# In-place gating of expert rows in a PSUM bank, in a macaron block of mixture-of-experts, windowed attention and mixture-of-experts

## The chip, the cores and the metric

The kernel runs on one core of a Trainium2 chip. The metric is the device time of one execution in microseconds; of three runs before the change the median is 1537.24 us (1536.88 to 1542.01). The engines are called PE (TensorE, matrix products), DVE (VectorE), ACT (ScalarE), POOL (GpSimd) and SP (which issues the DMAs).

## The reference, cut to what matters

The input is 16 blocks of 512 tokens with 256 features. Each block goes through three residual steps: half of a feed-forward layer on the normalised input, windowed attention (16 heads, window 64), and half of the same feed-forward layer again. The feed-forward layer has a shared expert and 8 routed experts with 128 hidden units each, and all nine are computed for all tokens:

```python
shared = silu(X @ sW1 + sb1) @ sW2 + sb2
activation = sqrt(softplus(logits))          # logits = X @ routing_W.T + expert_bias
top_vals, top_idx = top_k(activation, 2)
combine = sum(one_hot(top_idx, 8) * top_vals[..., None], axis=-2)
hdn = silu(einsum('nd,edh->enh', Xf, rW1) + rb1)
y = einsum('enh,ehd->end', hdn, rW2) + rb2
routed = einsum('ne,end->nd', combine, y)
x = x + 0.5 * (shared + routed)
```

The kernel writes silu(h) as h/2 * (1 + tanh(h/2)), and puts the gate of a token (combine) onto the hidden row ahead of the second layer.

## The kernel before, in words

**Passes.** A pass is one feed-forward layer of one block: p is the first of a block, q the second, so there are 32 passes of nine experts, 288 experts in all, counted by g = 9 * pass + expert. Between p and q of a block stands its attention. Several blocks are worked on at once: p of a later block, attention of the next and q of an earlier one are interleaved.

**An expert.** PE makes the first layer transposed (hidden units on partitions, 512 tokens along a row) into one bank of the PSUM tile gb (step H, six matmuls: high and low parts of two 128-row halves). ACT takes tanh of the bank with half the bias, into tt (step t, line 805). DVE then makes a: (h + bias) * gate from the bank into the SBUF buffer ag (step a, line 1021; line 1014 for the shared expert, which has no gate). DVE makes g: (tt + 1) * ag, in place in ag (step g, line 1027). ACT rounds ag to its high part gh (step gh, line 790), POOL subtracts it for the low part gl (step gl, line 687), and PE multiplies both with the second layer's weights into yb (step Y). There are two buffers each of tt, ag, gh and gl: ag may be overwritten when POOL has made gl of two experts ago, and line 1009 makes a wait for that.

**The banks.** gb has three banks, handed round in PE's order to every step that needs one: the first layers (H), the transposes of the normalised rows (X, and aX for attention), the routing logits (L), the transposed gates (C), and attention's Q, V and O products. So a bank's next user is the third user on. Ahead of its first matmul, take_bank (line 1059) waits until the bank's previous user has been read: for an H that is a's semaphore f_a (line 1078). Short matmuls named Zg, which keep PE at work, wait in the same way.

**Attention.** Scores of one window (step S, line 1152) go to the PSUM tile sb_, DVE takes their mask and row maximum (step mx, line 949) and frees sb_ by that, ACT takes exp, DVE the reciprocal of the sum (ri), POOL multiplies (pn), and PE transposes (P, line 1161).

**The order.** Each engine's steps stand in a list written out by hand in ORDER, HEAD and TAIL (a step name with the block or an offset to it; ORDER is repeated for each block, HEAD and TAIL stand ahead and behind). Each engine works through its list strictly in order, and semaphores hold a step until its inputs are there. In DVE's list a and g of an expert mostly have other steps between them (in 165 of 288 cases), for instance `pa4-4 mx5-5 pg4-4`.

**SP.** The gates of an expert are spread over the partitions by a DMA into one of four buffers (tile gate), which starts when an earlier a has read that buffer.

Of the kernel before, what the change touches and what calls it, by code (L numbers as in the profile page):

```python
# [86 lines left out]
pN1=0 Wl1s=0 Wlrw=0 pxl0=0 pxl1=0 Wl1r=0 pLr=0 pLq=0 pR1=0 pa0=0 pg0=0 pR2=0 Wl2s=0 Wl2r=0 Wl1t=0 pa1=0
pa2=0 pg1=0 pg2=0 pN1=1 Wb=0 pa3=0 Wl2t=0 pg3=0 pa4=0 Wlvo=0 pg4=0 pa5=0 Wlqk=0 pg5=0 pa6=0 pg6=0 pa7=0
pg7=0 pa8=0 pxl0=1 pg8=0 pxl1=1 pa0=1 pg0=1 pT=0 aN1=0 pLr=1 pLq=1 pR1=1 pN1=2 axl0=0 axl1=0 pR2=1 ql00=0
ql01=0 vl0=0 vl1=0 pa1=1 pa2=1 pg1=1 pg2=1 ql10=0 pa3=1 pa4=1 pg3=1 pg4=1 ql11=0 pa5=1 pg5=1 mx0=0 mx1=0  # L90
ri0=0 pa6=1 pg6=1 ri1=0 mx2=0 mx3=0 ri2=0 pa7=1 pa8=1 pg7=1 pg8=1 mx4=0 ri3=0 pxl0=2 pxl1=2 mx5=0 ri4=0
ri5=0 mx6=0 pLr=2 mx7=0 pLq=2 ri6=0 ri7=0 pa0=2 pT=1 mx8=0 pg0=2 aN1=1 mx9=0 ri8=0 pR1=2 ri9=0 mx10=0 mx11=0
pR2=2 axl0=1 axl1=1 ctl0=0 ri10=0 ri11=0 ql00=1 mx12=0 ql01=1 ri12=0 mx13=0 pa1=2 ri13=0 pg1=2 mx14=0 ri14=0
mx15=0 pa2=2 ql10=1 pg2=2 ri15=0 ql11=1 vl0=1 pa3=2 pg3=2 pa4=2 pg4=2 mx0=1 ctl1=0 mx1=1 ri0=1 vl1=1 ri1=1
aR0=0 pa5=2 mx2=1 pg5=2 aR1=0 qN1=0 ri2=1 pa6=2 pN1=3 pg6=2 mx3=1 ri3=1 mx4=1 pa7=2 pa8=2 pg7=2 pg8=2 ri4=1
mx5=1 qxl0=0 qxl1=0 mx6=1 ri5=1 qLr=0 ri6=1 mx7=1 qLq=0 qR1=0 ri7=1 mx8=1 pT=2 qa0=0 qR2=0 aN1=2 ri8=1 mx9=1
# [86 lines left out]
qT=9 ri0=11 mx1=11 ctl1=10 ri1=11 vl1=11 mx2=11 aR0=10 mx3=11 ri2=11 mx4=11 ri3=11 pa1=12 pg1=12 aR1=10
pa2=12 qN1=10 pg2=12 pa3=12 pN1=13 pg3=12 pa4=12 mx5=11 pg4=12 ri4=11 mx6=11 pa5=12 ri5=11 pg5=12 qxl0=10
ri6=11 pa6=12 qxl1=10 pg6=12 mx7=11 qLr=10 qLq=10 qR1=10 pa7=12 ri7=11 pg7=12 mx8=11 pa8=12 qR2=10 pg8=12
mx9=11 ri8=11 qa0=10 qg0=10 mx10=11 ri9=11 pT=12 aN1=12 ri10=11 mx11=11 ctl0=11 qa1=10 qa2=10 qg1=10 qg2=10
pxl0=13 ri11=11 mx12=11 pxl1=13 qa3=10 qg3=10 mx13=11 qa4=10 qg4=10 ri12=11 axl0=12 axl1=12 pLr=13 ri13=11
pLq=13 mx14=11 ql00=12 pR1=13 ql01=12 ri14=11 qa5=10 pR2=13 qg5=10 qa6=10 qg6=10 mx15=11 qa7=10 qg7=10
qa8=10 ri15=11 qg8=10 pa0=13 ql10=12 pg0=13 vl0=12 mx0=12 ql11=12 qT=10 ri0=12 mx1=12 ctl1=11 ri1=12 vl1=12
mx2=12 aR0=11 mx3=12 ri2=12 ri3=12 mx4=12 pa1=13 pa2=13 pg1=13 aR1=11 pg2=13 qN1=11 ri4=12 pa3=13 mx5=12  # L190
pg3=13 pa4=13 pN1=14 pg4=13 ri5=12 pa5=13 mx6=12 pg5=13 pa6=13 qxl0=11 ri6=12 qxl1=11 pg6=13 mx7=12 qLr=11
qLq=11 qR1=11 pa7=13 ri7=12 pg7=13 mx8=12 pa8=13 qR2=11 pg8=13 mx9=12 ri8=12 mx10=12 qa0=11 ri9=12 qg0=11
pT=13 ri10=12 aN1=13 mx11=12 ctl0=12 qa1=11 qg1=11 ri11=12 pxl0=14 qa2=11 mx12=12 qg2=11 qa3=11 qg3=11
axl0=13 mx13=12 qa4=11 ri12=12 qg4=11 mx14=12 ri13=12 axl1=13 pxl1=14 ri14=12 qa5=11 qg5=11 ql00=13 ql01=13
pLr=14 pLq=14 pR1=14 qa6=11 mx15=12 qg6=11 qa7=11 pR2=14 qg7=11 ri15=12 qa8=11 vl0=13 qg8=11 pa0=14 pg0=14
ql10=13 mx0=13 ql11=13 qT=11 ri0=13 mx1=13 ctl1=12 ri1=13 vl1=13 mx2=13 aR0=12 mx3=13 ri2=13 mx4=13 ri3=13
pa1=14 pg1=14 aR1=12 pa2=14 qN1=12 pg2=14 pa3=14 ri4=13 pg3=14 pN1=15 mx5=13 pa4=14 pg4=14 pa5=14 pg5=14
mx6=13 ri5=13 qxl0=12 pa6=14 qxl1=12 mx7=13 ri6=13 pg6=14 ri7=13 qLr=12 qLq=12 qR1=12 pa7=14 mx8=13 pa8=14
pg7=14 qR2=12 pg8=14 ri8=13 mx9=13 qa0=12 qg0=12 ri9=13 ctl0=13 mx10=13 pT=14 mx11=13 ri10=13 aN1=14 qa1=12
qa2=12 qg1=12 qg2=12 ri11=13 mx12=13 pxl0=15 mx13=13 qa3=12 qg3=12 ri12=13 qa4=12 pxl1=15 qg4=12 ri13=13  # L200
mx14=13 axl0=14 axl1=14 pLr=15 ri14=13 pLq=15 pR1=15 ql00=14 ql01=14 mx15=13 qa5=12 pR2=15 qg5=12 ri15=13
qa6=12 qg6=12 qa7=12 qg7=12 qa8=12 qg8=12 vl0=14 pa0=15 pg0=15 ql10=14 mx0=14 ql11=14 qT=12 ri0=14 mx1=14
ctl1=13 ri1=14 vl1=14 mx2=14 aR0=13 mx3=14 ri2=14 ri3=14 mx4=14 pa1=15 pa2=15 aR1=13 pg1=15 qN1=13 mx5=14
ri4=14 pg2=15 pa3=15 pg3=15 ri5=14 mx6=14 pa4=15 pg4=15 pa5=15 mx7=14 pg5=15 qxl0=13 ri6=14 mx8=14 pa6=15
qxl1=13 ri7=14 pg6=15 ri8=14 pa7=15 qLr=13 pg7=15 qLq=13 qR1=13 mx9=14 pa8=15 pg8=15 qR2=13 ri9=14 mx10=14
qa0=13 ctl0=14 qg0=13 mx11=14 pT=15 ri10=14 aN1=15 ri11=14 mx12=14 ri12=14 qa1=13 qa2=13 qg1=13 qg2=13
mx13=14 qa3=13 axl0=15 qa4=13 qg3=13 qg4=13 ri13=14 axl1=15 qa5=13 qg5=13 ql00=15 ql01=15 qa6=13 qg6=13
mx14=14 ri14=14 ql10=15 ql11=15 mx15=14 qa7=13 qg7=13 ri15=14 qa8=13 qg8=13 mx0=15 vl0=15 mx1=15 ri0=15
qT=13 mx2=15 ri1=15 ctl1=14 ri2=15 mx3=15 vl1=15 aR0=14 mx4=15 ri3=15 aR1=14 ri4=15 mx5=15 qN1=14 mx6=15
ri5=15 mx7=15 ri6=15 ri7=15 mx8=15 qxl0=14 qxl1=14 mx9=15 ri8=15 qLr=14 ri9=15 qLq=14 qR1=14 ctl0=15 qa0=14  # L210
mx10=15 qg0=14 qR2=14 mx11=15 ri10=15 mx12=15 ri11=15 ri12=15 mx13=15 ri13=15 mx14=15 qa1=14 ri14=15 mx15=15
qg1=14 qa2=14 ri15=15 qg2=14 qa3=14 qg3=14 qa4=14 qg4=14 ctl1=15 qa5=14 qg5=14 aR0=15 aR1=15 qa6=14 qN1=15
# [1073 lines left out]
```

## Time and profile before

| | before |
|---|---|
| median of 3 runs | 1537.24 us |
| profiled execution, first to last instruction | 1534.7 us |
| mean granted clock of TensorE in it | 0.998 |
| PE busy | 1500.8 us (98%) |
| DVE busy | 1159.2 us (76%) |
| ACT busy | 1132.0 us (74%) |
| POOL busy | 802.3 us (52%) |

The profiled execution's own time is the span in the second row; the runs include what lies around it. The busy share is the mean over a pipeline in which every engine waits for others, and PE's matmuls overlap, so its 98% doesn't mean that no faster order is possible; it means that little of the span is a wait on PE.

### The profile page before, as it was taken

What the parts mean: (1) busy time and instruction counts of PE and PEld (TensorE: products, weight loads), DVE (VectorE), ACT (ScalarE), POOL (GpSimd) and SP (SyncE); (2) the same over time, 40 slices, a digit from 0 to 9 for tenths busy, and PEclk for the clock granted to TensorE, in tenths of its full rate; (3) what the DMA queues carried; (4) which work ended last, traced back from release to release, by engine and by line L of the source; (5) the groups of instructions that cost most, each with busy time, mean ns of one, the idle gap of its engine ahead of it and who ended that gap; (6) DMA issues with size and microseconds to landing.
All of it is one profiled execution on the core that took longest, in us unless ns stands there. A gap on an engine that the chain in (4) does not pass through costs nothing.

```text
span 1534.7 us, 41465 instructions
## 1 busy us (share of the span) xinstructions
PE 1500.8 (98%) x13997; PEld 1355.1 (88%) x13997; DVE 1159.2 (76%) x4773; ACT 1132.0 (74%) x3416; POOL 802.3 (52%) x794
## 2 busy tenths in 40 slices
...
GB/s 120 32 190 148 151 112 192 84 180 132 98 173 106 193 98 149 144 105 185 92 182 117 131 133 122 188 84 180 130 98 174 109 187 82 141 120 129 128 57 28
DMA packets 264408, 199.66 MB, mean 130 GB/s; under 512 B 150875, under 2 KB 220934, under 8 KB 264198
## 3 DMA queue, kind: packets, MB, share of 16 engines
...
q0 software_dynamic: 32, 0.07, 0.0%
q10 hardware_dynamic: 178, 0.02, 0.0%
HBM read 141.86 MB, written 42.43 MB: 120 GB/s over the span
## 4 chain that ended last, share of the span: by engine, by line
PE 62%; DVE 14%; SPq 6%; issue 6%; DMA 4%; ACT 4%; POOL 4%; DVEq 0%; POOLq 0%; ACTq 0%
PE gb L1083 8%; PE gb L1085 8%; PE gb L1084 8%; PE yb L1083 6%; PE yb L1085 6%; PE yb L1084 6%; PE ptb L1161 5%; PE sb_ L1152 4%; SPq L594 3%; PE cxb L1180 3%; DMA gate<-gates_pair 2%; POOL gl L687 2%; DVE pr L949 2%; SPq L589 2%; PE gb L1202 2%
## 5 line engine op out<-in xcount | busy, mean ns | idle before, releaser
L687 POOL TENSOR_TENSOR gl<-ag,gh 128x512 fp32r<-128x512 f32 x288 | 387.4, 1350 | 309.8 <-ACT gh L790 305.9
L743 ACT ACTIVATE pr<-pr,mx 128x128 f32<-128x128 f32 x1024 | 397.2, 392 | 37.9 <-DVE mx L949 34.3
L670 POOL TENSOR_TENSOR pr<-pr,rinv 128x512 f32<-128x512 f32 x256 | 277.9, 1092 | 230.5 <-DVE rinv L957 229.1
L1083 PE MATMUL yb<-w2h,gh 128*128 128x256 f32 x1152 | 334.1, 290 | 3.3 <-POOL gl L687 2.8
L1084 PE MATMUL yb<-w2h,gl 128*128 128x256 f32 x1152 | 321.5, 279 | 0.0
L1085 PE MATMUL yb<-w2l,gh 128*128 128x256 f32 x1152 | 321.5, 279 | 0.0
L949 DVE CUSTOM_DVE_ANT_0 pr<-sb_,mask 128x128 f32<-128x128 f32 x1024 | 236.1, 286 | 71.8 <-PE ptb L1161 47.4
L805 ACT ACTIVATE tt<-gb,b1half 128x512 f32<-128x512 f32 x288 | 195.8, 681 | 117.3 <-PE gb L1085 101.2
L1083 PE MATMUL gb<-xh,w1h 128*128 128x512 f32 x576 | 241.4, 419 | 2.7 <-DVE ag L1021 2.5
L790 ACT ACTIVATE gh<-ag 128x512 fp32r<-128x512 f32 x288 | 178.8, 627 | 85.4 <-DVE ag L1027 51.7
L1021 DVE SCALAR_TENSOR_TENSOR ag<-gb,b,gate 128x512 f32<-128x512 f32 x256 | 188.7, 745 | 66.7 <-ACT tt L805 34.5
L1027 DVE SCALAR_TENSOR_TENSOR ag<-tt,ag 128x512 f32<-128x512 f32 x288 | 229.1, 803 | 3.6
L1085 PE MATMUL gb<-xl,w1h 128*128 128x512 f32 x576 | 227.7, 395 | 0.0
L1084 PE MATMUL gb<-xh,w1l 128*128 128x512 f32 x576 | 226.7, 394 | 0.0
L1083 PEld LDWEIGHTS yb<-w2h,gh 128*128 128x128 f32 x1152 | 216.4, 188 | 11.0 <-POOL gl L687 7.1
L1084 PEld LDWEIGHTS yb<-w2h,gl 128*128 128x128 f32 x1152 | 216.6, 188 | 2.5
L1085 PEld LDWEIGHTS yb<-w2l,gh 128*128 128x128 f32 x1152 | 216.1, 188 | 0.0
L743 ACT ACTIVATION_READ_ACCUMULATOR pr<-pr,mx 128x1 f32 x1024 | 194.8, 190 | 0.0
L749 ACT ACTIVATE pt<-ptb 128x512 f32<-128x512 f32 x256 | 149.9, 586 | 45.8 <-PE ptb L1161 45.4
L1152 PE MATMUL sb_<-ks,qs 128*128 128x128 f32 x1024 | 153.9, 273 | 9.4 <-DVE mx L949 7.4
L1161 PE MATMUL ptb<-ident,pr 128*128 128x128 f32 x1024 | 158.4, 277 | 1.5 <-POOL pr L670 0.9
L1152 PEld LDWEIGHTS sb_<-ks,qs 128*128 128x128 f32 x1024 | 137.1, 190 | 21.4 <-DVE mx L949 11.9
...
## 6 DMA issues: line engine op xcount, KB each, us to landing
...
ks<-qk_dram SPq DMA_DIRECT2D x256, 128.0 KB, 2.9
qs<-qk_dram SPq DMA_DIRECT2D x512, 64.0 KB, 2.5
...
```

Source lines behind the costliest of these rows:

```text
L670: nc.gpsimd.tensor_tensor(pr[:, k], pr[:, k], rinv[:, k, :].unsqueeze(2).to_broadcast([P, NP, P]), ALU.mult).then_inc(a_pn, 1)
L687: nc.gpsimd.tensor_tensor(gl[:, k, :], ag[:, k, :], gh[:, k, :].bitcast(F32), ALU.subtract).then_inc(f_gl, 1)
L743: nc.scalar.activation(pr[:, k, r, :], pr[:, k, r, :], ACT.Exp, bias=mx[:, k, r:r + 1], scale=-1.0, accum_out=rsum[:, k, r:r + 1]).then_in ...
L805: nc.scalar.activation(tt[:, g % NTT, :], bank("%sH%d" % (s[0], e), b), ACT.Tanh, bias=b1half[:, e:e + 1], scale=0.5).then_inc(f_t, 1)
L949: nc.vector.tensor_tensor_reduce(out=pr[:, k, r, :], in0=sb_[:, r, :], in1=mask[:, min(j % NW, 1), :], scale=-SCALE, scalar=3e38, op0=ALU. ...
L1021: nc.vector.scalar_tensor_tensor(ag[:, k, :], hbk, b1[:, e:e + 1], gate[:, m, :], ALU.add, ALU.mult).then_inc(f_a, 1)
L1027: nc.vector.scalar_tensor_tensor(ag[:, k, :], tt[:, g % NTT, :], 1.0, ag[:, k, :], ALU.add, ALU.mult).then_inc(f_g, 1)
L1083: nc.tensor.matmul(dst, ah, bh, start=start, stop=False, **kw)
L1084: nc.tensor.matmul(dst, al, bh, start=False, stop=False, **kw)
L1085: return nc.tensor.matmul(dst, ah, bl, start=False, stop=stop, **kw)
L1152: mm = nc.tensor.matmul(sb_[:, r, :], qs[:, w // 4, r, w % 4].rearrange("p h q -> p (h q)"), ks[:, r, k0:k0 + P], start=True, stop=True)
L1161: mm = nc.tensor.transpose(ptb[:, r * P:(r + 1) * P], pr[:, k, r, :], ident[:])
```

## The change

The step a writes its result back into the bank of gb that it reads, and no longer waits for ag to be free. The step g reads the bank in place of ag, writes ag, and takes over the wait for ag. PE's take_bank waits for g in place of a. In DVE's lists each g is moved to stand right behind its a; all else keeps its order. Nothing is changed on the other engines.

```diff
                     g = NE * n + e
-                    k = g % NG
                     dve.wait_ge(f_t, g + 1)
-                    wait(dve, f_gl, g + 1 - NG)
                     hbk = bank("%sH%d" % (s[0], e), b)
                     if e == 0:
-                        nc.vector.tensor_scalar(ag[:, k, :], hbk, b1[:, 0:1], None, ALU.add).then_inc(f_a, 1)
+                        nc.vector.tensor_scalar(hbk, hbk, b1[:, 0:1], None, ALU.add).then_inc(f_a, 1)
...
-                        nc.vector.scalar_tensor_tensor(ag[:, k, :], hbk, b1[:, e:e + 1], gate[:, m, :],
-                                                       ALU.add, ALU.mult).then_inc(f_a, 1)
+                        nc.vector.scalar_tensor_tensor(hbk, hbk, b1[:, e:e + 1], gate[:, m, :], ALU.add, ALU.mult).then_inc(f_a, 1)
...
                     dve.wait_ge(f_a, g + 1)
-                    nc.vector.scalar_tensor_tensor(ag[:, k, :], tt[:, g % NTT, :], 1.0, ag[:, k, :],
+                    wait(dve, f_gl, g + 1 - NG)
+                    nc.vector.scalar_tensor_tensor(ag[:, k, :], tt[:, g % NTT, :], 1.0, bank("%sH%s" % (s[0], s[2]), b),
                                                    ALU.add, ALU.mult).then_inc(f_g, 1)
...
-                        pe.wait_ge(f_a, NE * nth(v, vb_) + int(v[2]) + 1)
+                        pe.wait_ge(f_g, NE * nth(v, vb_) + int(v[2]) + 1)
```

The list that DVE repeats for each block, its first lines:

```diff
-qT-7 ri0-5 mx1-5 ctl1-6 ri1-5 vl1-5 mx2-5 aR0-6 mx3-5 ri2-5 mx4-5 ri3-5 pa1-4 pg1-4 aR1-6 pa2-4 qN1-6 pg2-4
-pa3-4 pN1-3 pg3-4 pa4-4 mx5-5 pg4-4 ri4-5 mx6-5 pa5-4 ri5-5 pg5-4 qxl0-6 ri6-5 pa6-4 qxl1-6 pg6-4 mx7-5
-qLr-6 qLq-6 qR1-6 pa7-4 mx8-5 pg7-4 pa8-4 qR2-6 pg8-4 mx9-5 ri7-5 ri8-5 qa0-6 qg0-6 ri9-5 pT-4 aN1-4 mx10-5
-qa1-6 qa2-6 qg1-6 qg2-6 ctl0-5 mx11-5 pxl0-3 pxl1-3 ri10-5 ri11-5 qa3-6 qg3-6 qa4-6 pLr-3 qg4-6 axl0-4
+qT-7 ri0-5 mx1-5 ctl1-6 ri1-5 vl1-5 mx2-5 aR0-6 mx3-5 ri2-5 mx4-5 ri3-5 pa1-4 pg1-4 aR1-6 pa2-4 pg2-4 qN1-6
+pa3-4 pg3-4 pN1-3 pa4-4 pg4-4 mx5-5 ri4-5 mx6-5 pa5-4 pg5-4 ri5-5 qxl0-6 ri6-5 pa6-4 pg6-4 qxl1-6 mx7-5 qLr-6
+qLq-6 qR1-6 pa7-4 pg7-4 mx8-5 pa8-4 pg8-4 qR2-6 mx9-5 ri7-5 ri8-5 qa0-6 qg0-6 ri9-5 pT-4 aN1-4 mx10-5 qa1-6
+qg1-6 qa2-6 qg2-6 ctl0-5 mx11-5 pxl0-3 pxl1-3 ri10-5 ri11-5 qa3-6 qg3-6 qa4-6 qg4-6 pLr-3 axl0-4 mx12-5 axl1-4
...
```

## Rows read from the trace of the kernel before

**Rows 1.** The head of the page: busy time and share of the span

```profile
span 1534.7 us, 41465 instructions
PE 1500.8 (98%) x13997; PEld 1355.1 (88%) x13997; DVE 1159.2 (76%) x4773; ACT 1132.0 (74%) x3416; POOL 802.3 (52%) x794
```

**Rows 2.** The view of waits: total us, times, longest us

```profile
PE sb_ L1152 <- DVE mx L949: 7.4, 12, 0.8
PE gb L1083 <- DVE ag L1021: 2.9, 4, 1.3
PE yb L1083 <- POOL gl L687: 2.8, 11, 0.5
```

**Rows 3.** Instructions of one line: min/median/max ns, first and last start

```profile
L1021 DVE SCALAR_TENSOR_TENSOR ag<-gb,b,gate x256: 712/748/754, 29.0 to 1525.5; 128x512 f32<-128x512 f32 x128
L1027 DVE SCALAR_TENSOR_TENSOR ag<-tt,ag x288: 655/690/1773, 22.5 to 1526.3; 128x512 f32<-128x512 f32 x144
L1044 DVE SCALAR_TENSOR_TENSOR xres<-yb,xres x32: 676/684/692, 57.6 to 1383.4; 128x512 f32<-128x512 f32 x32
L687 POOL TENSOR_TENSOR gl<-ag,gh x288: 1262/1292/2968, 23.9 to 1528.1; 128x512 fp32r<-128x512 f32 x144
```

**Rows 4.** Timeline, DVE and PE near 887: start us, us, engine, line, operation

```profile
886.90 0.75 DVE L1021 SCALAR_TENSOR_TENSOR ag<-gb,b,gate 128x512 f32<-128x512 f32 x1 [1.30 <-DMA gate<-gates_pair]
887.69 0.69 DVE L1027 SCALAR_TENSOR_TENSOR ag<-tt,ag 128x512 f32<-128x512 f32 x1
887.71 0.50 PE L1083 MATMUL gb<-xh,w1h 128*128 128x512 f32 x1
```

**Rows 5.** Timeline: first and last of the 61 short hand-overs

```profile
28.97 1.41 DVE L1021 SCALAR_TENSOR_TENSOR ag<-gb,b,gate 128x512 f32<-128x512 f32 x2 [0.81 <-ACT gate L797]
29.78 0.50 PE L1083 MATMUL gb<-xh,w1h 128*128 128x512 f32 x1
1510.22 0.75 DVE L1021 SCALAR_TENSOR_TENSOR ag<-gb,b,gate 128x512 f32<-128x512 f32 x1
1511.34 0.40 PE L1083 MATMUL gb<-xh,w1h 128*128 128x512 f32 x1
```

**Rows 6.** Timeline, DVE and PE near 809

```profile
807.63 0.06 DVE L838 MEMSET spare<- 128x1 f32 x1 [1.03 <-PE ptb L1161]
808.52 0.75 DVE L1021 SCALAR_TENSOR_TENSOR ag<-gb,b,gate 128x512 f32<-128x512 f32 x1
809.30 1.14 DVE L1027 SCALAR_TENSOR_TENSOR ag<-tt,ag 128x512 f32<-128x512 f32 x1
809.61 0.41 PE L1190 MATMUL gb<-ident,xn 128*128 128x128 f32 x2
```

**Rows 7.** Timeline, DVE and PE near 806

```profile
805.82 0.09 DVE L949 DVE_READ_ACCUMULATOR2_ANT mx<- 128x1 f32 x1
806.48 0.33 PE L1152 MATMUL sb_<-ks,qs 128*128 128x128 f32 x2
```

**Rows 8.** The page's costliest groups: busy us, mean ns

```profile
L687 POOL TENSOR_TENSOR gl<-ag,gh 128x512 fp32r<-128x512 f32 x288 | 387.4, 1350 | 309.8 <-ACT gh L790 305.9
L1027 DVE SCALAR_TENSOR_TENSOR ag<-tt,ag 128x512 f32<-128x512 f32 x288 | 229.1, 803 | 3.6
```

**Rows 9.** Timeline, DVE: first and last of ten long g outside 60 to 1440

```profile
40.00 1.77 DVE L1027 SCALAR_TENSOR_TENSOR ag<-tt,ag 128x512 f32<-128x512 f32 x1
1524.04 1.55 DVE L1027 SCALAR_TENSOR_TENSOR ag<-tt,ag 128x512 f32<-128x512 f32 x1
```

**Rows 10.** Groups of DVE by form: busy us, mean ns, idle before

```profile
L928 DVE TENSOR_TENSOR qkl<-gb,qkh 128x512 fp32r<-128x512 f32 x64 | 42.9, 686 | 12.1 <-ACT qkh L731 11.5
L933 DVE COPY va<-gb 128x256 f32<-128x256 f32 x32 | 13.5, 423 | 14.1 <-ACT va L737 13.0
```

**Rows 11.** Timeline, DVE and PE: from the routing logits to mx9

```profile
815.02 0.19 DVE L865 TENSOR_TENSOR lg<-gb,ebias 128x32 f32<-128x32 f32 x1 [0.61 <-PE gb L1202]
825.78 0.33 PE L1152 MATMUL sb_<-ks,qs 128*128 128x128 f32 x1 [0.73 <-DVE mx L949]
```

More of the change, by code:

```diff
@@ L36 @@
     "DVE": """
-qT-7 ri0-5 mx1-5 ctl1-6 ri1-5 vl1-5 mx2-5 aR0-6 mx3-5 ri2-5 mx4-5 ri3-5 pa1-4 pg1-4 aR1-6 pa2-4 qN1-6 pg2-4
-pa3-4 pN1-3 pg3-4 pa4-4 mx5-5 pg4-4 ri4-5 mx6-5 pa5-4 ri5-5 pg5-4 qxl0-6 ri6-5 pa6-4 qxl1-6 pg6-4 mx7-5
-qLr-6 qLq-6 qR1-6 pa7-4 mx8-5 pg7-4 pa8-4 qR2-6 pg8-4 mx9-5 ri7-5 ri8-5 qa0-6 qg0-6 ri9-5 pT-4 aN1-4 mx10-5
-qa1-6 qa2-6 qg1-6 qg2-6 ctl0-5 mx11-5 pxl0-3 pxl1-3 ri10-5 ri11-5 qa3-6 qg3-6 qa4-6 pLr-3 qg4-6 axl0-4
-mx12-5 axl1-4 pLq-3 pR1-3 ql00-4 ri12-5 mx13-5 ql01-4 pR2-3 ri13-5 qa5-6 qa6-6 qg5-6 qg6-6 mx14-5 ql10-4
-ql11-4 qa7-6 qg7-6 ri14-5 mx15-5 ri15-5 vl0-4 qa8-6 qg8-6 pa0-3 pg0-3 mx0-4
+qT-7 ri0-5 mx1-5 ctl1-6 ri1-5 vl1-5 mx2-5 aR0-6 mx3-5 ri2-5 mx4-5 ri3-5 pa1-4 pg1-4 aR1-6 pa2-4 pg2-4 qN1-6
+pa3-4 pg3-4 pN1-3 pa4-4 pg4-4 mx5-5 ri4-5 mx6-5 pa5-4 pg5-4 ri5-5 qxl0-6 ri6-5 pa6-4 pg6-4 qxl1-6 mx7-5 qLr-6
+qLq-6 qR1-6 pa7-4 pg7-4 mx8-5 pa8-4 pg8-4 qR2-6 mx9-5 ri7-5 ri8-5 qa0-6 qg0-6 ri9-5 pT-4 aN1-4 mx10-5 qa1-6
+qg1-6 qa2-6 qg2-6 ctl0-5 mx11-5 pxl0-3 pxl1-3 ri10-5 ri11-5 qa3-6 qg3-6 qa4-6 qg4-6 pLr-3 axl0-4 mx12-5 axl1-4
+pLq-3 pR1-3 ql00-4 ri12-5 mx13-5 ql01-4 pR2-3 ri13-5 qa5-6 qg5-6 qa6-6 qg6-6 mx14-5 ql10-4 ql11-4 qa7-6 qg7-6
+ri14-5 mx15-5 ri15-5 vl0-4 qa8-6 qg8-6 pa0-3 pg0-3 mx0-4
 """,
@@ L86 @@
     "DVE": """
[L87 to L96, printed above, removed]
@@ L97 @@
-qg0=0 ctl0=1 mx10=1 ri9=1 qa1=0 qg1=0 mx11=1 qa2=0 pxl0=3 qg2=0 ri10=1 mx12=1 pxl1=3 qa3=0 qg3=0 qa4=0
-ri11=1 qg4=0 ri12=1 axl0=2 axl1=2 pLr=3 mx13=1 pLq=3 ri13=1 qa5=0 pR1=3 ql00=2 ql01=2 qa6=0 qg5=0 qg6=0
-pR2=3 mx14=1 vl0=2 ri14=1 qa7=0 qg7=0 mx15=1 ri15=1 qa8=0 ql10=2 qg8=0 pa0=3 pg0=3 mx0=2 ql11=2
+pN1=0 Wl1s=0 Wlrw=0 pxl0=0 pxl1=0 Wl1r=0 pLr=0 pLq=0 pR1=0 pa0=0 pg0=0 pR2=0 Wl2s=0 Wl2r=0 Wl1t=0 pa1=0 pg1=0
+pa2=0 pg2=0 pN1=1 Wb=0 pa3=0 pg3=0 Wl2t=0 pa4=0 pg4=0 Wlvo=0 pa5=0 pg5=0 Wlqk=0 pa6=0 pg6=0 pa7=0 pg7=0 pa8=0
@@ new lines @@
+pg8=0 pxl0=1 pxl1=1 pa0=1 pg0=1 pT=0 aN1=0 pLr=1 pLq=1 pR1=1 pN1=2 axl0=0 axl1=0 pR2=1 ql00=0 ql01=0 vl0=0 vl1=0
+pa1=1 pg1=1 pa2=1 pg2=1 ql10=0 pa3=1 pg3=1 pa4=1 pg4=1 ql11=0 pa5=1 pg5=1 mx0=0 mx1=0 ri0=0 pa6=1 pg6=1 ri1=0
+mx2=0 mx3=0 ri2=0 pa7=1 pg7=1 pa8=1 pg8=1 mx4=0 ri3=0 pxl0=2 pxl1=2 mx5=0 ri4=0 ri5=0 mx6=0 pLr=2 mx7=0 pLq=2
+ri6=0 ri7=0 pa0=2 pg0=2 pT=1 mx8=0 aN1=1 mx9=0 ri8=0 pR1=2 ri9=0 mx10=0 mx11=0 pR2=2 axl0=1 axl1=1 ctl0=0 ri10=0
+ri11=0 ql00=1 mx12=0 ql01=1 ri12=0 mx13=0 pa1=2 pg1=2 ri13=0 mx14=0 ri14=0 mx15=0 pa2=2 pg2=2 ql10=1 ri15=0
@@ new lines @@
+ql11=1 vl0=1 pa3=2 pg3=2 pa4=2 pg4=2 mx0=1 ctl1=0 mx1=1 ri0=1 vl1=1 ri1=1 aR0=0 pa5=2 pg5=2 mx2=1 aR1=0 qN1=0
+ri2=1 pa6=2 pg6=2 pN1=3 mx3=1 ri3=1 mx4=1 pa7=2 pg7=2 pa8=2 pg8=2 ri4=1 mx5=1 qxl0=0 qxl1=0 mx6=1 ri5=1 qLr=0
+ri6=1 mx7=1 qLq=0 qR1=0 ri7=1 mx8=1 pT=2 qa0=0 qg0=0 qR2=0 aN1=2 ri8=1 mx9=1 ctl0=1 mx10=1 ri9=1 qa1=0 qg1=0
+mx11=1 qa2=0 qg2=0 pxl0=3 ri10=1 mx12=1 pxl1=3 qa3=0 qg3=0 qa4=0 qg4=0 ri11=1 ri12=1 axl0=2 axl1=2 pLr=3 mx13=1
+pLq=3 ri13=1 qa5=0 qg5=0 pR1=3 ql00=2 ql01=2 qa6=0 qg6=0 pR2=3 mx14=1 vl0=2 ri14=1 qa7=0 qg7=0 mx15=1 ri15=1
@@ L100 @@
+qa8=0 qg8=0 ql10=2 pa0=3 pg0=3 mx0=2 ql11=2
 """,
@@ L182 @@
     "DVE": """
[L183 to L212, printed above, removed]
@@ L213 @@
-qg6=14 qa7=14 qg7=14 qa8=14 qg8=14 qxl0=15 qxl1=15 qLr=15 qLq=15 qT=14 qR1=15 qa0=15 qg0=15 qR2=15 qa1=15
-qg1=15 qa2=15 qg2=15 qa3=15 qg3=15 qa4=15 qg4=15 qa5=15 qg5=15 qa6=15 qg6=15 qa7=15 qg7=15 qa8=15 qg8=15
-qT=15
+qT=9 ri0=11 mx1=11 ctl1=10 ri1=11 vl1=11 mx2=11 aR0=10 mx3=11 ri2=11 mx4=11 ri3=11 pa1=12 pg1=12 aR1=10 pa2=12
+pg2=12 qN1=10 pa3=12 pg3=12 pN1=13 pa4=12 pg4=12 mx5=11 ri4=11 mx6=11 pa5=12 pg5=12 ri5=11 qxl0=10 ri6=11 pa6=12
+pg6=12 qxl1=10 mx7=11 qLr=10 qLq=10 qR1=10 pa7=12 pg7=12 ri7=11 mx8=11 pa8=12 pg8=12 qR2=10 mx9=11 ri8=11 qa0=10
```

28 lines of the change are left out of this document (added).

## The prediction, made before the result was known

> **What bounds the kernel now.** I began with the head of the page [rows 1]: TensorE is busy for 1500.8 of 1534.7 us, so all of its idle time together is 33.9 us, 2.2%. That is the ceiling of any gain. Next the view of waits, TensorE alone [rows 2]: it waits longest in total for the row maxima (mx, 7.4 us), then for VectorE to free a bank of gb (2.9 us, 4 times), then for the low halves gl from GpSimd (2.8 us). The reader is to see that VectorE, at 76%, is not the bound, and that it still ends most of TensorE's waits: an edit on VectorE counts only where such a wait sits. The third view is one line's instructions, for the durations [rows 3], and the fourth the timeline, to see how long after its release each bank is written again.
>
> **The change, part by part.** I call the first product of an expert "a" (line 1021, line 1014 for the shared expert) and the product with tanh "g" (line 1027). There are 288 of each.
>
> *The release of the bank.* Before, TensorE may write a bank again when a has read it; after the change, only when g has read it. In the block near 887 [rows 4] a starts at 886.90 and takes 0.75 us, TensorE's next matmul into that bank starts 0.06 us after a's end, and g, which already stands right behind, ends at 888.38. With the change that matmul starts at some 888.43: 0.72 us later. A bank's next user is the third one on, so most hand-overs have room. I took from the timeline, for the 285 a's whose bank is used again, the time from a's end to that next matmul, and call a hand-over short where it is under 0.77 us (0.03 to g's start, 0.69 of g, 0.05 to TensorE). Where the new order also puts the earlier expert's g ahead of this a (qa1 qg1 qa2 qg2 for qa1 qa2 qg1 qg2), a itself moves by some 0.64 us, and the bound is 1.41 us. By this, 61 hand-overs are short, by 24.0 us in all. Their first and last stand in the front [rows 5]; the first row there holds two a's, of which the first ends 0.75 us in. They come in families: the fourth and fifth H of a pass (17, 9.2 us) [rows 4] and the second transpose X1 behind expert 5 (12, 3.3 us). The second family in an undisturbed block [rows 6]: a ends at 809.27, X1 starts at 809.61, and it needs 810.04, so 0.43 us are missing. VectorE can't do that a earlier, since the row ahead of it waited 1.03 us for TensorE.
>
> *What the moved g delays.* Each g that moves up pushes what stood between it and its a back by one g. On TensorE that shows first at the row maxima: mx5 stood ahead of pg4 and now stands behind it. There [rows 7] mx ends at 805.91, pg4 follows, and the score matmuls that need its bank begin at 806.48, so 0.57 us of room meet a push of 0.68 us: 0.11 us are lost. 14 of the 32 displaced mx have less room than 0.68 us, and lack 5.8 us in all. Together with the banks this makes 75 short places and 29.8 us. They are not additive: where TensorE has just stood, the next deadline moves with it. If only the largest in each cluster (under 4 us apart) counts, it is 21.6 us; if the largest among places under 15 us apart, 15.0 us. I take 18: between the clusters VectorE mostly waits for TensorE again [rows 6], so the shift is carried on, but not always.
>
> *Wait for gl.* It moves from a to g. A g always comes after its a, which had waited for the same gl, so nothing new can be held up; a may run ahead of that wait. The cost is nothing below and nothing above. SP's loads of the gate go on counting a, which stays its last reader.
>
> *Duration of g.* One operand now comes from the bank. With both in SBUF g took 655 to 1773 ns, median 690, mean 803; a, which reads one operand from PSUM, never left 712 to 754, and the residual add, the same operation with one operand from PSUM and no per-partition scalar, is at 684 [rows 3, 8]. So I put g at 0.69 us always, and the 288 x (803 - 690) = 32 us of long ones go. The Trainium skill (SBUF — State Buffer, "Who interferes with whom") says that a VectorE instruction with two SBUF inputs contends with a GpSimd instruction that reads SBUF and that one with a single SBUF input doesn't; the rows agree in their spread, and the GpSimd side does too, with gl at 1292 ns median and up to 2968 [rows 3]. Of these 32 us few lie on the path: the long g's matter where a, g, gh, gl and Y run in single file, which is the first 60 and the last 95 us; ten g's there are longer than 0.72 us, the first and the last of them shown [rows 9], and lie 5.8 us above 0.69 in all; I credit 4.
> The errata table of the Trainium skill (VectorE: DVE Perf Modes, "The TRN2 errata — SBUF-src ops pay a fixed extra latency per instruction") speaks against the change: 120 fixed cycles for a PSUM source against 58, an estimate of 65 ns more for g. By it the short places lack 24.4 in place of 21.6 us, some 3 us more in the sum; the rows show 684 against 690 and no such step.
>
> *Duration of a.* No row shows VectorE writing PSUM. From below I take 0.68 us, the residual add [rows 3]; from above 0.75 + 0.53 = 1.28 us, if reads and writes of one bank took turns (512 columns are worth twice the 0.26 us between a 256-column and a 512-column read of gb [rows 10]). I take 0.75 us, as now, nearest to its own row: only the destination differs, and TensorE adds into these banks at full pace. The low end makes the clusters 19.5 us, the high end 56.5.
>
> *gh, gl and Y.* In 165 of 288 cases g now follows a at once where another instruction stood between, so gh and gl come earlier. That takes away TensorE's waits for gl, 2.8 us [rows 2]: I credit 3. A cost is the tie a to g: the two don't overlap (0.78 us from start to start [rows 4]), where with another instruction between they do by some 0.08; 165 x 0.1 = 16 us of VectorE, half of what the short g's give back.
>
> *Sum.* +18 - 4 - 3 = +11 us on the profiled execution, whose own time is 1534.7 us; the median of the runs, 1537.24, is 2.5 above it, so 1548.
>
> **The rivals.**
> 1. *The shift is given back: no change that can be measured* (less than 0.5%, 7.7 us, either way). For it: in nine blocks TensorE stands 0.73 us for mx ahead of the tenth score product [rows 11], 6.6 us that a shift of TensorE could eat. Against it: that chain runs on VectorE without a pause from 815.02, and starts by waiting for TensorE's logits, so it shifts along. If it does give back: 11 - 6.6, about 1542.
> 2. *Faster, by the freed port.* If the 32 us of VectorE and the shorter gl pull the late a's forward by more than their g's cost, the waits for mx, gl and the banks go (7.4 + 2.8 + 2.9 [rows 2]): 13 us less, 1524. It decides where an a queues behind long g's by over 0.43 us. Against it: the a's shown [rows 4, 6] queue behind a DMA (1.30 us) and behind TensorE (1.03 us), which no g speeds up.
> 3. *A bank serves reads and writes in turn.* Then a takes 1.28 us: 56.5 - 7 = +50 us, 1587. Nothing in the profile speaks for it.
> 4. *The edit does nothing on the path*, since the third user on is always far off: 1537. The 48 hand-overs with less than 0.70 us speak against it; it counts with rival 1.
>
> **How the numbers follow.** Forecast 0.57 (its own range 1544 to 1556), rivals 1 and 4 together 0.30, rival 2 0.07, rival 3 0.06. The range 1536 to 1564 takes in the forecast with the clusters counted at 15.0 as well as at 29.8, and rival 1; outside are rivals 2 and 3. Half a per cent puts the limits at 1529.6 and 1544.9: slower 0.55 + 0.02 + 0.06 = 0.63, same 0.02 + 0.28 + 0.01 = 0.31, faster 0.06.
>
> **What would show it.** In the changed kernel's waits the rows "PE and PEld of gb released by line 1027" should hold 10 to 20 us on TensorE, against 2.9 us for line 1021 now; the wait of the score product for mx should be no smaller than 7.4 us; g's mean 690 ns with a maximum below 760, gl's mean under 1310 ns; a's median 748 ns. TensorE's busy time should stay near 1501 us and the whole loss be idle time. Wrong would be: a above 0.85 us (rival 3), the stall ahead of the tenth score product gone (rival 1), or bank waits no longer than now (rivals 2 and 4).

## The result, and the profile after

The changed kernel takes 1574.14 us (median of four runs, 1570.09 to 1575.94) against 1537.06 us for the kernel before in the same comparison: a ratio of 1.0234 with a 95% interval of 1.0208 to 1.0261. The forecast of 1548 had the sign right and the size wrong: +37 us where +11 was forecast, and outside the range (1536 to 1564).

In the changed kernel a is line 1017, g is line 1023, and every other line has moved up by two to four. First the head of its page; it answers to [rows 1].

```profile
span 1570.8 us, 41708 instructions
PE 1514.9 (96%) x13997; PEld 1362.1 (87%) x13997; DVE 1148.2 (73%) x4773; ACT 1135.7 (72%) x3416; POOL 766.4 (49%) x794
```

The span grew by 36.1 us. TensorE's busy time grew by 14.1 and its idle time by 22.0 (from 33.9 to 55.9), so the loss is not idle time alone. VectorE and GpSimd became lighter, by 11 and 36 us, and the kernel slower: neither was the bound.

Next the view of waits of the kernel after, TensorE alone (total us, times, longest us); it answers to [rows 2].

```profile
PE gb L1206 <- DVE cfs L999: 14.7, 13, 1.4
PE gb L1079 <- DVE ag L1023: 11.4, 16, 1.5
PE gb L1186 <- DVE ag L1023: 7.2, 13, 1.7
PE sb_ L1148 <- DVE mx L947: 3.7, 14, 0.7
PE yb L1079 <- POOL gl L685: 0.6, 2, 0.3
```

The second and third lines are the forecast's wait for the bank. The first is one that the forecast doesn't speak of: C, the transposes of the routing coefficients (cfs), waits 13 times for the last instruction of R2. Before the change that wait was this line, of the same view:

```profile
PE gb L1210 <- DVE cfs L1001: 0.8, 3, 0.3
```

The wait for mx halved, and that for gl nearly went. Now the lines that answer to [rows 3], of the kernel after, and in their last place the last instruction of R2 (min/median/max ns, first and last start):

```profile
L1017 DVE SCALAR_TENSOR_TENSOR gb<-gb,b,gate x256: 724/754/761, 29.3 to 1561.5; 128x512 f32<-128x512 f32 x128
L1023 DVE SCALAR_TENSOR_TENSOR ag<-tt,gb x288: 686/687/691, 22.8 to 1562.3; 128x512 f32<-128x512 f32 x144
L685 POOL TENSOR_TENSOR gl<-ag,gh x288: 1262/1290/1642, 24.2 to 1564.3; 128x512 fp32r<-128x512 f32 x144
L999 DVE TENSOR_TENSOR cfs<-cfs x32: 191/193/1311, 25.7 to 1538.4; 128x32 f32<-128x32 f32 x32
```

The durations that were forecast are all there: g never leaves 686 to 691 ns (it went up to 1773), and a writes PSUM in 754 ns against 748. The last line carries the surprise: an instruction of 0.19 us that at times takes up to 1.31, and far more often than before (mean 507 ns against 227).

The timeline shows why. The kernel after, a block near 847, VectorE, GpSimd and TensorE (start us, us, engine, line, operation, idle time before it and what ended that):

```profile
845.17 0.69 DVE L1023 SCALAR_TENSOR_TENSOR ag<-tt,gb 128x512 f32<-128x512 f32 x1
...
846.47 1.26 POOL L685 TENSOR_TENSOR gl<-ag,gh 128x512 fp32r<-128x512 f32 x1 [2.65 <-ACT gh L788]
846.62 1.15 DVE L999 TENSOR_TENSOR cfs<-cfs 128x32 f32<-128x32 f32 x1
...
847.83 0.66 PE L1206 MATMUL gb<-ident,cfs 128*128 128x128 f32 x4 [1.18 <-DVE cfs L999]
...
848.68 0.55 PE L1148 MATMUL sb_<-ks,qs 128*128 128x128 f32 x3 [0.20 <-DVE mx L947]
```

The same place in the kernel before:

```profile
823.85 0.19 DVE L1001 TENSOR_TENSOR cfs<-cfs 128x32 f32<-128x32 f32 x1
823.96 0.69 DVE L1027 SCALAR_TENSOR_TENSOR ag<-tt,ag 128x512 f32<-128x512 f32 x1
...
824.44 1.34 POOL L687 TENSOR_TENSOR gl<-ag,gh 128x512 fp32r<-128x512 f32 x1 [2.65 <-ACT gh L790]
824.46 0.60 PE L1210 MATMUL gb<-ident,cfs 128*128 128x128 f32 x4
```

Before, the last instruction of R2 started 0.59 us ahead of expert 7's gl on GpSimd and ended 0.42 us ahead of C, and pg8 came behind it. After, pg8 stands ahead of R2. The six small instructions of R2 move back by one g, and the last of them, which has both inputs in SBUF, starts 0.15 us after gl and lasts until gl is done: 1.15 us in place of 0.19. TensorE stands for 1.18 us ahead of C. The tenth score product, which stood for 0.73 us [rows 11], now stands for 0.20: part of the loss is given back there, as rival 1 had it. The Trainium skill (SBUF — State Buffer, "Who interferes with whom") says that a VectorE instruction with two SBUF inputs contends with a GpSimd instruction that reads SBUF; here the trace agrees, and the contention that left g came back in R2.

Ten of the thirteen waits at C are over 1.1 us long. In seven of them it is that last instruction that lasts 1.1 to 1.3 us; in the other three, those of 1.41 us, it is the copy ahead of it (line 997), which has one SBUF input. It starts 0.03 us after gl:

```profile
285.41 1.26 POOL L685 TENSOR_TENSOR gl<-ag,gh 128x512 fp32r<-128x512 f32 x1 [2.58 <-ACT gh L788]
285.44 1.27 DVE L997 CAST cfs<-cfs 128x32 fp32r<-128x32 f32 x1
```

**The clock.** TensorE's mean granted clock fell from 0.998 to 0.992. The view of windows, the kernel after, around such a place (busy us and instructions of PE, its weight loads, DVE, ACT and POOL, then PEclk, the granted clock, and the DMAs):

```profile
751.90:755.30 3.40, 2.02 (x16) 1.54 (x16) 3.27 (x17) 2.83 (x8) 2.71 (x3) 1.00 0.01 2
755.30:758.70 3.40, 3.40 (x19) 3.40 (x18) 0.85 (x2) 2.67 (x10) 3.14 (x4) 0.51 0.33 73
758.70:762.10 3.40, 3.40 (x21) 2.94 (x21) 2.38 (x6) 2.66 (x6) 0.97 (x1) 0.99 0.66 243
```

In the first stretch TensorE was busy for 2.02 of 3.40 us (C's pause of 1.18 us lies in it); in the next the granted clock is 0.51, the 1.2 GHz level; in the third it is 2.4 GHz again. In the timeline of the same stretch (TensorE, kernel after) the matmuls of 256 columns follow each other at 0.21 us, and once the clock is back at 0.12:

```profile
756.10 0.41 PE L1079 MATMUL yb<-w2h,gh 128*128 128x256 f32 x1
756.31 0.41 PE L1080 MATMUL yb<-w2h,gl 128*128 128x256 f32 x1
...
759.06 0.28 PE L1079 MATMUL yb<-w2h,gh 128*128 128x256 f32 x1
759.18 0.28 PE L1080 MATMUL yb<-w2h,gl 128*128 128x256 f32 x1
```

Ahead of the kernel's end there are seven such stretches after the change and two before it. I compared the starts of the same matmuls in both traces, from one to the next over the whole run. Of the 36.1 us, 22.0 are idle time, 7.2 are matmuls in stretches of half clock, and 7.0 lie in short distances that the profile doesn't call idle; their cause was not looked for.

### The profile page after: what moved, and what is told of

Same layout as the page of the kernel before. It is cut to its first block, busy times and chain, and to the rows that moved or that the text cites. A ratio compares the mean times of both kernels' runs of the same rounds, so it can differ in the third digit from the quotient of the medians.

```text
span 1570.8 us, 41708 instructions
## 1 busy us (share of the span) xinstructions
PE 1514.9 (96%) x13997; PEld 1362.1 (87%) x13997; DVE 1148.2 (73%) x4773; ACT 1135.7 (72%) x3416; POOL 766.4 (49%) x794
## 4 chain that ended last, share of the span: by engine, by line
PE 61%; DVE 15%; SPq 6%; issue 6%; DMA 6%; ACT 5%; POOL 1%; DVEq 0%; POOLq 0%; ACTq 0%
PE gb L1079 9%; PE gb L1081 8%; PE gb L1080 8%; PE yb L1079 6%; PE yb L1081 6%; PE yb L1080 6%; PE ptb L1157 5%; PE sb_ L1148 4%; SPq L592 3%; DMA gate<-gates_pair 3%; PE cxb L1176 3%; DVE gb L1017 3%; ACT pr L741 2%; DVE pr L947 2%; SPq L587 2%
## 5 line engine op out<-in xcount | busy, mean ns | idle before, releaser
L685 POOL TENSOR_TENSOR gl<-ag,gh 128x512 fp32r<-128x512 f32 x288 | 370.8, 1291 | 329.4 <-ACT gh L788 324.9
L668 POOL TENSOR_TENSOR pr<-pr,rinv 128x512 f32<-128x512 f32 x256 | 264.8, 1042 | 256.7 <-DVE rinv L955 254.5
L1017 DVE SCALAR_TENSOR_TENSOR gb<-gb,b,gate 128x512 f32<-128x512 f32 x256 | 192.5, 752 | 63.2 <-ACT tt L803 42.3
L1023 DVE SCALAR_TENSOR_TENSOR ag<-tt,gb 128x512 f32<-128x512 f32 x288 | 197.9, 687 | 22.2 <-POOL gl L685 12.4
```

Of the source, the lines that this page charges most:

```text
L668: nc.gpsimd.tensor_tensor(pr[:, k], pr[:, k], rinv[:, k, :].unsqueeze(2).to_broadcast([P, NP, P]), ALU.mult).then_inc(a_pn, 1)
L685: nc.gpsimd.tensor_tensor(gl[:, k, :], ag[:, k, :], gh[:, k, :].bitcast(F32), ALU.subtract).then_inc(f_gl, 1)
L1017: nc.vector.scalar_tensor_tensor(hbk, hbk, b1[:, e:e + 1], gate[:, m, :], ALU.add, ALU.mult).then_inc(f_a, 1)
```

## The experiments

Two theories stood against each other. **Late release:** TensorE waits for g's bank, and that is the loss. **Pushed R2:** the loss is R2 behind pg8, and C's wait with it. A third question was whether the lower clock comes from the pauses. Every ratio is to the kernel before, timed in the same comparison.

| kernel | median us | ratio (95%) |
|---|---|---|
| changed kernel | 1574.14 | 1.0234 (1.0208 to 1.0261) |
| o1: order alone | 1592.63 | 1.0372 (1.0336 to 1.0408) |
| o2: order and late release | 1592.32 | 1.0381 (1.0341 to 1.0420) |
| o4: order alone, R2 back | 1573.01 | 1.0247 (1.0224 to 1.0269) |
| o3: order alone, pause at C filled | 1599.15 | 1.0423 (1.0405 to 1.0444) |
| i1: changed kernel, R2 back | 1557.70 | 1.0146 (1.0116 to 1.0175) |
| i2: changed kernel, gl behind R2 | 1562.76 | 1.0166 (1.0130 to 1.0201) |
| z: changed kernel, pause at C filled | 1573.14 | 1.0248 (1.0231 to 1.0264) |
| b1: kernel before, mx9 ahead of pg8 | 1543.78 | 1.0060 (1.0044 to 1.0076) |
| i4: in place, mixed order, mx9 ahead | 1565.75 | 1.0191 (1.0173 to 1.0209) |
| i5: in place, mixed order | 1554.62 | 1.0125 (1.0105 to 1.0145) |
| n1: i1 without the hold | 1545.13 | 1.0064 (1.0049 to 1.0079) |
| n2: its pair with the hold | 1559.93 | 1.0161 (1.0144 to 1.0178) |

**o1 and o2: the order alone, then the late release on top.** o1 is the kernel before with the three new lists of VectorE, a and g as they were. o2 adds the line of take_bank:

```diff
-                        pe.wait_ge(f_a, NE * nth(v, vb_) + int(v[2]) + 1)
+                        pe.wait_ge(f_g, NE * nth(v, vb_) + int(v[2]) + 1)
```

> The kernel before with nothing but the new order of VectorE's list: a and g still work in SBUF, and a bank is free once a has read it. Theory (the order costs by itself: the routing step R2 now stands behind pg8, and its last subtraction, two operands in SBUF, runs into GpSimd's gl of expert 7, so the transposes C wait some 1.2 us in 13 blocks): 1550 to 1558 us, with 10 to 15 us of TensorE waiting for cfs. Rival 1 (the whole loss is the bank held until g): 1534 to 1540 us, no waits for cfs. Rival 2 (the access to PSUM costs): as rival 1.

> The new order and the late release of the bank (TensorE waits for g in place of a), but a writes SBUF and g reads SBUF as before. Theory (order and hold make the loss, the in-place access none): 1568 to 1580 us, with 10 us or more of waits for cfs and 15 us or more for banks. Rival 2 (the access to PSUM costs): under 1560 us.

The new order by itself costs 58 us, more than the whole change. The wait for cfs came as expected, but both times lie far above what was expected, o1 by 35 us and o2 by 12. TensorE's waits in o1 (view of waits):

```profile
PE gb L1208 <- DVE cfs L999: 14.1, 14, 1.2
PE sb_ L1150 <- DVE mx L947: 12.7, 27, 1.1
PE gb L1198 <- DVE xl L972: 6.8, 12, 0.8
PE gb L1081 <- DVE ag L1019: 4.0, 8, 1.0
```

and in o2:

```profile
PE gb L1081 <- DVE ag L1025: 15.1, 22, 1.8
PE gb L1208 <- DVE cfs L999: 15.1, 14, 1.4
PE gb L1188 <- DVE ag L1025: 12.6, 15, 1.9
PE sb_ L1150 <- DVE mx L947: 3.4, 13, 0.7
```

C's wait is there without the in-place edit, so the order makes it. The late release adds 23 us of bank waits, and 15 us of waits for mx and xl went in exchange. The medians of o1 and o2 are the same, but the granted clock differs: 0.980 to 0.981 in the runs of o1, 0.989 to 0.990 in three of o2's four. The two profiled executions are alike in clock (0.981 and 0.982), and there o2 is 9.1 us longer (1599.8 against 1590.7). So the late release isn't free here; n1 and n2 below price it where g no longer runs into GpSimd as often (in o1 its mean is 858 ns). From o2 to the changed kernel the in-place operand differs, and with it the place of the wait for ag; it gives back some 20 us (57 us above the kernel before against 37).

**i1 and i2: R2 alone.** i1 is the changed kernel with R2 ahead of pg8 again, in five places of the lists; i2 leaves the order and lets GpSimd's gl of expert 7 wait for R2:

```diff
-qLq-6 qR1-6 pa7-4 pg7-4 mx8-5 pa8-4 pg8-4 qR2-6 mx9-5 ...
+qLq-6 qR1-6 pa7-4 pg7-4 mx8-5 pa8-4 qR2-6 pg8-4 mx9-5 ...
```

```diff
+                    if s == "pgl7" and 2 < b < B - 1:
+                        pool.wait_ge(f_cf, NCF * nth("q", b - 2) + NCF)
```

> The changed kernel with one step put back: R2 ahead of pg8 in all blocks where the change had them swapped. Theory: the 13 waits of C for cfs (14.7 us) go, the wait of the tenth score product for mx comes back to 0.73 us in some nine blocks (5 us more than now), and half-speed stretches of the clock that follow the C waits go too: 1555 to 1562 us. Rival 1 (the bank alone): 1571 to 1577 us.

> The changed kernel with the order as it is, but GpSimd's gl of expert 7 of the first layer (blocks 3 to 14) held until R2 of two blocks earlier is done, so that the two don't overlap. Theory (some 0.95 of the 1.2 us is the last subtraction of R2 blocked by gl, the rest the push by pg8): that subtraction is back at 0.19 us, C waits 0.2 to 0.4 us, 1556 to 1566 us. If the push alone made the wait: 1572 us or more, since gl comes later.

Waits of TensorE in i1:

```profile
PE gb L1079 <- DVE ag L1023: 10.4, 17, 1.3
PE sb_ L1148 <- DVE mx L947: 8.4, 14, 1.0
PE gb L1186 <- DVE ag L1023: 8.1, 14, 1.4
PE gb L1206 <- DVE cfs L999: 1.5, 2, 1.0
```

Five swapped words take back some 14 us: 22.8 above the kernel before in place of 37.1 (15.3 between the two profiled spans, 1555.5 against 1570.8). C's wait falls from 14.7 to 1.5 us, that for mx grows from 3.7 to 8.4 and the bank waits stay. In i2 R2's last instruction is short again, though R2 still stands behind pg8:

```profile
PE gb L1208 <- DVE cfs L1001: 4.5, 12, 1.0
```

Its mean is 295 ns against 507 in the changed kernel, and C's wait is 4.5 us, 12 times. So of C's 14.7 us some 10 (14.7 - 4.5) are the contention with gl and some 3 (4.5 - 1.5) the push itself. The pushed R2 is a cause, worth less than half of the loss.

**o4: R2 back, in the order alone.**

```diff
-... pa7-4 pg7-4 mx8-5 pa8-4 pg8-4 qR2-6 mx9-5 ...
+... pa7-4 pg7-4 mx8-5 pa8-4 qR2-6 pg8-4 mx9-5 ...
```

> The kernel with the new order alone (1593 us), but R2 ahead of pg8 as in the kernel before. Theory (the pushed R2 is the main cost of the order, by its wait and the clock behind it): 1552 to 1566 us, waits for cfs under 2 us, under 8 stretches at half clock. Rival (what the other moved g's push back, mx5 and xl1, costs as much): 1575 us or more.

It gives back 20 us, and 37 remain: above the expected range, and near the rival, by which the other pushes cost as much. Its largest wait is that for mx (17.5 us, 26 times), and xl is late 12 times, by 6.8 us in all. With the operand in place xl is late by 1.3 us (i1). The traces show why: in o1, pg6, which now stands ahead of qxl1, lasts 1.33 us each time that xl is late in the middle of the run, while g in i1 never lasts longer than 0.69 us.

**n1 and n2: the price of the hold.** Both are i1 with a g that doesn't read the bank, so that the release can be put at a or at g with everything else the same. The product with a's result is left out:

```diff
-                    nc.vector.scalar_tensor_tensor(ag[:, k, :], tt[:, g % NTT, :], 1.0, bank("%sH%s" % (s[0], s[2]), b),
-                                                   ALU.add, ALU.mult).then_inc(f_g, 1)
+                    nc.vector.tensor_scalar(ag[:, k, :], tt[:, g % NTT, :], b1[:, 0:1], b1[:, 1:2], ALU.add, ALU.mult).then_inc(f_g, 1)
```

n1 releases at a (f_a in take_bank), n2 at g (f_g).

> The kernel after with R2 ahead of pg8; g reads tt and two per-partition scalars alone (the product with a's result is left out), so it still has one SBUF input, and TensorE takes a bank again as soon as a is done. Theory 'the late release is what is left': the bank waits fall from 18.5 us to under 4 us and the time from 1557.7 to 1536-1543. Rival 'the bank waits only take the place of others', as where the late release was added to the new order with a in SBUF (1592.6 against 1592.3): waits for mx and xl grow instead, and the time stays at 1551-1558.

> The same with g of tt alone, but TensorE takes a bank again only when g is done. It is the pair of the run without the hold: their difference is the price of the late release and nothing else. Theory 'late release': 15 to 20 us above its pair, near 1553-1558 (a little under 1557.7 if the new g is shorter than 0.69 us), bank waits 14-19 us. Rival: within 5 us of its pair.

Waits of TensorE in n1:

```profile
PE sb_ L1147 <- DVE mx L947: 11.4, 18, 1.0
PE gb L1078 <- DVE gb L1017: 1.9, 4, 0.8
```

and in n2:

```profile
PE gb L1078 <- DVE ag L1023: 15.5, 26, 1.1
PE sb_ L1147 <- DVE mx L947: 8.6, 13, 1.0
PE gb L1185 <- DVE ag L1023: 5.9, 12, 0.9
```

The hold costs 14.8 us (1559.93 - 1545.13). The bank waits grow by 19.5 us and that for mx shrinks by 2.8: the larger part isn't given back. Both times lie about 2 us above what was expected. The stand-in is no exact g: its median is 548 ns and its mean 697 (n1) and 686 (n2), since it too runs into GpSimd at times, up to 1685 ns. The mean is that of the in-place g (687), and n2 is within 2.2 us of i1, so the pair can be read for it. n1 is also the nearest to what the new order costs without late release and pushed R2, with the stand-in g: 9.6 us above the kernel before. Its wait for mx is 11.4 us where the kernel before has 7.4 [rows 2].

**b1, i4 and i5: moving other steps.** b1 is the kernel before with mx9 ahead of pg8. i4 is in place, with the order of before except that pg1, pg2, pg3, pg5, qg4 and qg5 stand right behind their a, and mx9 ahead of pg8. i5 is i4 without the move of mx9.

```diff
-... pa8-4 qR2-6 pg8-4 mx9-5 ...
+... pa8-4 qR2-6 mx9-5 pg8-4 ...
```

> The kernel before with one swap in VectorE's list: mx9 ahead of pg8, so that the tenth score product needn't wait for a g. Theory (its 0.73 us wait in nine blocks ends on VectorE's list alone): the wait falls under 0.2 us, 1528 to 1533 us. Rival (g, gh, gl and Y of expert 8 then come late by as much): within 2 us of the kernel before.

> The changed kernel's in-place a and late release, but in the old order except where the bank is needed at once: only the g of pa1, pa2, pa3, pa5, qa4 and qa5 stand right behind their a, and mx9 stands ahead of pg8. Theory (the order of R2, xl1, mx5 and mx8 makes most of the loss, the bank some 8 to 12 us of it, and the shorter g gives some back): 1536 to 1548 us, waits for banks 8 to 15 us, none for cfs. Rival (holding the bank costs as it does in the changed kernel): 1555 us or more.

> In place, with the order of before except that pg1, pg2, pg3, pg5, qg4 and qg5 stand right behind their a; mx9 where it was. Theory 'each step that is moved past a deadline costs where its own user waits': without the move of mx9 (worth 8 us in the kernel before) the mixed order falls from 1565.8 to 1556-1560, as good as R2 put back alone (1557.7), with bank waits still 20 us or more. Rival 'bank waits hide the move of mx9': 1563-1568.

b1 is 0.6% slower, which no theory had. The wait that was to shrink didn't (tenth score product, still 0.73 us a block), and Y of expert 8 has to wait for its gl. The view of waits and a line of the timeline of b1:

```profile
PE yb L1083 <- POOL gl L687: 8.9, 20, 1.3
```

```profile
743.43 0.39 PE L1083 MATMUL yb<-w2h,gh 128*128 128x256 f32 x1 [0.50 <-POOL gl L687]
```

[rows 2] have 2.8 us there; the rest is some 0.5 us in nearly every block. In the in-place kernel the same move costs 11 us (i4 against i5), and i4 came out in its rival's range. i5 is the fastest of the in-place kernels that compute the whole product, at 1554.62, still 1.25% slower than before, and its bank waits are no smaller than i1's:

```profile
PE gb L1079 <- DVE ag L1023: 12.3, 22, 1.8
PE gb L1186 <- DVE ag L1023: 9.9, 15, 2.3
```

No kernel that holds the bank came near the kernel before. The change with the list of before as it was wasn't run: TensorE would wait for a bank that only g frees, and g stand behind a step of VectorE that waits for TensorE. So part of the new order belongs to the change.

**o3 and z: is it the pause that lowers the clock?** Matmuls of 128 columns that feed nothing were put ahead of C, ten in o3 (on o1), six in z (on the changed kernel); each shows as two in the trace:

```diff
-U5-5 qH0-6 S9-5 P6-5 qC-6 S10-5 ...
+U5-5 qH0-6 S9-5 P6-5 Zg6-6 qC-6 S10-5 ...
```

> The kernel with the new order alone (1593 us), and ten dummy matmuls of 128 columns ahead of each transpose of the gates C in the second passes of blocks 0 to 12 or so, where TensorE otherwise stands 1.2 us for cfs. C itself comes no earlier. Theory (each such pause is followed by 3.4 us at half clock, and half of the order's loss is that): the stretches at half clock fall from 18 to under 8 and the time to 1568 to 1582 us. Rival (the clock has another cause, and the pause itself is the loss): 1590 to 1600 us, as many stretches as before.

> The kernel after with six matmuls of 128 columns that feed nothing put ahead of C (some 1.3 us on TensorE, where it stood for 1.2). Theory 'the clock drops because TensorE stands': the stretches of half clock behind C (at 567.6, 755.3 and 943.1 in the kernel after) are gone, TensorE's wait at C falls from 14.7 us to under 4 us, and the time is 1567-1573, some 1.7 us less for each stretch that is gone. Rival 'the drops don't hang on the pause': as many stretches of half clock behind C as before, 1573-1579.

The wait at C in z (view of waits), and a stretch behind C that was at half clock in the changed kernel (view of windows):

```profile
PE gb L1206 <- DVE cfs L999: 1.5, 2, 1.0
```

```profile
753.80:757.20 3.40, 3.40 (x25) 3.09 (x25) 1.40 (x4) 3.40 (x10) 3.38 (x4) 1.00 0.39 130
```

In z TensorE waits at C for 1.5 us in place of 14.7, and all three stretches of half clock behind C (567.6, 755.3, 943.1 us) are gone in the profiled execution; the four that are left lie in the first 185 us and near 1481, where the changed kernel has four too. The clock of that execution is 0.996 in place of 0.992; in the other runs it is 0.992 to 0.993 in place of 0.989 to 0.990. The time doesn't move beyond its spread (1573.14). Six such matmuls take 1.34 us. Ahead of C they stand in twelve blocks, some 16 us in all, and give back 13 us of wait and an estimated 5 us of slow matmuls (three stretches of 3.4 us at half the clock). The edit did one thing more: the repeated list also runs them for the last three blocks, whose C stands in another list, and there they lie in one lump, with no pause to fill (timeline of z):

```profile
1080.85 4.23 PE L1088 MATMUL gb<-ident 128*128 128x128 f32 x36
```

It puts the next product off by 4.0 us. So the time of z says little against the theory: without the lump it would be near 1569 us, an estimate from these rows.

o3 has such a lump too (60 matmuls near 1103 us, 6.7 us), and its time lies in its rival's range. It has 13 stretches of half clock ahead of its end where o1 has 18. No half clock stands behind C any more, but there it came at another place, once in nearly every block. The view of windows of o3, such a stretch and the one ahead of it:

```profile
751.30:754.70 3.40, 2.83 (x52) 2.50 (x51) 2.55 (x11) 2.18 (x9) 3.21 (x3) 1.00 0.62 168
754.70:758.10 3.40, 3.40 (x18) 3.40 (x18) 2.69 (x12) 1.17 (x5) 0.28 (x1) 0.50 0.43 96
```

What stands ahead of it is the routing product, in the timeline of o3:

```profile
753.05 0.28 PE L1198 MATMUL gb<-rw,xh 128*128 128x16 f32 x1 [0.57 <-DVE xl L972]
753.18 0.25 PE L1200 MATMUL gb<-rw,xl 128*128 128x8 f32 x1
```

Here TensorE stood for 0.57 us only, and then ran matmuls of 8 and 16 columns. In o3 half clock followed all 12 waits for xl, in o1 6 of 12 and in o4 8 of 12; in the kernels without that wait the same product is hardly ever followed by it. The pauses at C were followed by half clock 3 times of 13 in the changed kernel, 7 of 14 in o1 and 9 of 14 in o2, and never in i2 (most pauses 0.3 us) or where they were filled (z, o3). So the pause as the cause of C's stretches is shown by these runs together, one profiled execution of each. Why only some of the pauses do it, why a shorter one does it at the routing product, and so why o1 loses some 22 us in stretches of half clock where the changed kernel loses 7, isn't settled.

## Why the prediction was wrong

A balance in profiled spans: i1 stands 15.3 us below the changed kernel (pushed R2, with its share of the clock), n1 13.6 below n2 (the hold), and n1 8.4 above the kernel before (the rest of the order). That is 37.3 against 36.1 measured; the 1.2 us between them are the difference of i1 and n2, which the balance takes as equal.

*The release of the bank.* Right in mechanism and near in size. 24.0 us of short places were counted; the waits for line 1023 are 18.6 us in 29 places (line 1079, mostly H, 11.4 where 9.2 were counted for H's largest family; X1 7.2 for 3.3), in i1 18.5, and by the pair n1 and n2 they cost 14.8 us. The sum had 18 us for the banks and mx together.

*What the moved g delays.* **This step failed.** The rule in it was right (each moved g pushes what stood ahead of it back by one g), but it was applied to mx only. R2 had stood between pa8 and pg8; it was never followed to C. It ended 0.42 us ahead of C, its last instruction started 0.59 us ahead of GpSimd's gl, and the push is 0.69. That is 15.3 us where the sum has nothing. The pushes of mx that were counted, 5.8 us, don't show in the changed kernel: behind C's stall the wait for mx fell from 7.4 to 3.7, and with R2 back it was 8.4. In n1, with neither that stall nor the hold, it is 11.4, 4.0 more than before. What makes up the rest of n1's 8.4 us was not taken apart.

*Gains.* Of the 4 us credited to the single-file parts nothing is seen: at the matmul that starts at 60 us before, the changed kernel is 0.9 us late, and from 1440 to the end it loses another 1.6. Of the 3 us for gl some 2 came (2.8 to 0.6). So of the 25 us by which the sum fell short, 15.3 are R2; for the remainder, hold and rest of the order come to 22.0 us where the sum had 18 - 4 - 3 = 11.

*Durations.* g at 0.69 always, a unchanged by the write to PSUM, gl's mean 1291 ns: as forecast. By the errata table of the Trainium skill (VectorE: DVE Perf Modes, "The TRN2 errata — SBUF-src ops pay a fixed extra latency per instruction") g would have grown by an estimated 65 ns; the runs show no such step: 687 ns after, against a median of 690 before.

*TensorE's busy time.* Forecast to stay near 1501 us, it is 1514.9, through the clock and the short distances. The sum had no term for the clock.

*Two readings* were off, without weight in the sum. The longest waits of TensorE leave out a single one of 5.2 us for GpSimd, which the change left as it was. And another step stands between a and g in 182 of the 288 cases; the 165 are those whose starts lie more than 0.8 us apart.

*Rivals.* 1: the give-back at the tenth score product happened (0.73 to 0.20), but out of C's stall, not out of the shift. 2: the time freed on VectorE (11 us) and GpSimd (36 us) didn't make the kernel faster than before; against o2, which has the new order and the late release with g's operand in SBUF, the operand in place gave back some 20 us. 3: fell with a at 754 ns. 4: fell with the 29 waits.

Slower had 0.63 of the chances, and that came; but the range took its upper end from terms that were in the sum, and none of them was R2. With R2 back (i1) the kernel is still 22.8 us slower than before, twice what was forecast.
